# Zero multiplies in two stands of TensorE, and one down projection moved, in a fused attention and expert layer

### What is the reference?

```python
x = x + attention(layernorm(x))            # 16 heads, two softmax maps each, causal
h = layernorm(x)
scores = sigmoid(h @ router_weight.T)      # top 2 of 16 experts, from 2 of 4 groups
h1 = einsum('th,ehi->tei', h, w_up)
routed = einsum('tei,eih->th', relu(h1)**2 * combine[:, :, None], w_down)
shared = relu(h @ shared_up)**2 @ shared_down
x = x + routed + shared
```

### What does the change do?

A new function issues a number of matmuls of an identity with a tile of zeros, 512 columns each. Nothing reads their result. It is called in two places: 16 of them in the last but one step of attention, before the third batch's rows are turned, into the bank that these turns write; and 40 of them in the experts' block, before the first sorted group is turned, again into the bank that the turns write. There the shared expert's last down projection, `down(3)`, is also moved ahead of the zeros and of `turn_in(0)`.

```diff
+def keep_busy(pe, K, ps, n):
+
+    for _ in range(n):
+        pe.matmul(ps, K.ident_b[:, :], K.zeros_b[:, 0:512], start=True, stop=True)
...
                     if n == 4 and i == STEPS - 2:
                         wait_slot(pe, "rows", LATE, 0)
+                        keep_busy(pe, K, pair_of("rows", LATE)[0], 16)
                         for c in range(KC):
                             turn_rows(pe, D, K, pair_of("rows", LATE)[c], LATE, c)
...
             pe.wait_ge(M.owners_ready, 1)
             packs = [pe.value_load(M.owner[0:1, j:j + 1], min_val=0, max_val=NE ** D.PACK - 1) for j in range(D.PACKS)]
+            down(3)
+            keep_busy(pe, K, M.ps_t[0][:, :], 40)
             turn_in(0)
-            down(3)
             pe.wait_ge(M.shared_added, 2 * B)
```

### What did one profiled run look like?

The page is one execution under the profiler, slowest core; times in us unless marked ns, Lnnn a source line. Parts: engine busy times, 40 slices in busy tenths (PEclk is TensorE's granted clock), DMA queues, the critical chain, the costliest instruction groups (busy, mean ns, idle before and its releaser), DMA issues. The chain is left out here.

```text
span 560.7 us, 11203 instructions
## 1 busy us (share of the span) xinstructions
PE 460.8 (82%) x3883; PEld 303.1 (54%) x3883; DVE 374.3 (67%) x690; ACT 308.4 (55%) x485; POOL 281.3 (50%) x522
## 2 busy tenths in 40 slices
PE   1899999999999998999989997889765469998700
PEld 0688444444444544545544553569654469888700
DVE  5684887888898888867898646485984034444415
ACT  2354147687877777766787657476344015466400
POOL 8000025767788677756576464316336003666630
PEclk9999659999999999979999898689978687999955
DMA  7077817666535833534353100002112423442139
GB/s 226 0 266 158 294 51 221 193 210 215 150 111 149 216 93 106 155 98 126 88 126 94 32 3 2 0 6 91 58 42 90 134 75 111 151 144 93 62 111 338
DMA packets 62245, 68.53 MB, mean 122 GB/s; under 512 B 7644, under 2 KB 47858, under 8 KB 62193
## 3 DMA queue, kind: packets, MB, share of 16 engines
q1 hardware_dynamic: 56736, 58.34, 35.2%
q0 software_dynamic: 3792, 8.43, 4.3%
q10 hardware_dynamic: 1664, 1.07, 0.6%
HBM read 35.74 MB, written 33.50 MB: 124 GB/s over the span
## 5 line engine op out<-in xcount | busy, mean ns | idle before, releaser
L1086 ACT ACTIVATE attend_probs<-ps_slot 128x1024 f32<-128x1024 f32 x160 | 163.6, 1023 | 75.6 <-PE ps_slot L1262 75.3
L992 POOL TENSOR_SCALAR_AFFINE_SELECT attend_probs<-attend_probs 128x512 f32<-128x512 f32 x128 | 79.9, 637 | 90.6 <-ACT attend_probs L1086 90.0
L1284 PE MATMUL ps_slot<-k_ring,q_ring 24*128 24x384 f32 (+3 forms) x512 | 86.8, 398 | 7.8 <-ACT attend_probs L1086 7.2
L1324 PE MATMUL attend_ps_pv<-attend_probs,v_ring 128*17 128x512 f32 (+3 forms) x1024 | 92.2, 458 | 0.0
L1159 DVE TENSOR_REDUCE attend_neg_max<-ps_slot 128x2 f32<-128x1024 f32 x64 | 77.9, 1221 | 21.3 <-PE ps_slot L1298 21.1
L1262 PE MATMUL ps_slot<-q_ring,k_ring 26*128 26x384 f32 (+3 forms) x512 | 84.6, 389 | 2.7 <-DVE attend_neg_max L1159 2.1
L1262 PEld LDWEIGHTS ps_slot<-q_ring,k_ring 26*128 26x128 f32 x512 | 43.0, 195 | 66.3 <-issue 38.9
L1165 DVE TENSOR_REDUCE attend_neg_max<-ps_slot 128x2 f32<-128x768 f32 x64 | 59.8, 935 | 12.9 <-PE ps_slot L1298 12.6
L1298 PE MATMUL ps_slot<-mask_b,ident_b 128*128 128x256 bf16 (+1 forms) x320 | 60.4, 274 | 0.0
L1284 PEld LDWEIGHTS ps_slot<-k_ring,q_ring 24*128 24x128 f32 x512 | 44.3, 201 | 18.0 <-ACT attend_probs L1086 12.2
L1534 POOL DMA_INDIRECT sorted_rows<-attn,experts_pos x32 | 32.4, 1013 | 28.1 <-DVE experts_pos L1703 19.1
(11 more groups left out here) (303 smaller groups left out, 1051.9 us busy)
## 6 DMA issues: line engine op xcount, KB each, us to landing
q_ring<-q_halves SPq DMA_DIRECT2D x64, 96.0 KB
k_ring<-k_halves SPq DMA_DIRECT2D x64, 96.0 KB
sorted_rows<-zeros_b SPq DMA_DIRECT2D x15, 387.0 KB, 4.2
experts_rows<-sorted_rows SPq DMA_DIRECT2D x11, 516.0 KB, 3.8
q_halves<-ffn_h SPq DMA_DIRECT2D x8, 512.0 KB, 4.3
k_halves<-ffn_h SPq DMA_DIRECT2D x8, 512.0 KB, 5.0
values<-v_stage SPq DMA_DIRECT2D x4, 544.0 KB, 6.0
v_ring<-values SPq DMA_DIRECT2D x32, 68.0 KB, 3.3
```

The source lines that it names most:

```text
L992: pool.affine_select(out=view, in_=view, pattern=[[0, SH], [1, P]], compare_op=ALU.is_ge, fill=0.0, base=0, channel_multiplier=-1).then_in ...
L1086: act.activation(M.probs[:, unit_at(i, n)], slot("s", i, n)[:, :, :], ACT.Exp).then_inc(M.exp_done, 1)
L1284: pe.matmul(ps[:, b, col:col + (tile + 1) * P], ring_rows(K.q_ring, i, b, g, rows, tile * P, P), ring_rows(K.k_ring, i, b, g, rows, 0, (ti ...
L1324: ins = pe.matmul(M.ps_pv[0][32 * s:32 * s + VW, kb * P:T], K.v_ring[:, i % VRING, kb, g, :], M.probs[:, unit_at(i, n), b, col:col + T - k ...
```

### What were the times without the change?

| | before |
|---|---|
| median of 3 runs (lowest to highest) | 566.19 us (563.38 to 570.16) |
| time of the profiled execution | 562.4 us |
| span of the profiled execution | 560.7 us |
| TensorE matmul busy | 460.8 us (82%), 3883 instructions |
| VectorE busy | 374.3 us (67%) |
| ScalarE busy | 308.4 us (55%) |
| GpSimd busy | 281.3 us (50%) |
| mean granted TensorE clock | 0.897 |

### What happened to the run time?

New time over old: 0.9858, so faster.

| | before | after |
|---|---|---|
| median (lowest to highest) | 566.27 us (562.07 to 573.73, 20 executions) | 558.64 us (554.17 to 565.59, 20 executions) |
| ratio of after to before | | 0.9858, 95% interval 0.9825 to 0.9890 |
| profiled execution, its span | 562.4 us, 560.7 us | 557.0 us, 555.3 us |
| TensorE matmul busy | 460.8 us | 467.0 us |
| mean granted TensorE clock | 0.897 | 0.915 |

The kernel became 7.6 us faster by the medians. The two traces show only 5.4 us of that, because single executions of either kernel spread over some 12 us and the traced one of before was among its shortest.

What follows compares the result with a forecast made beforehand. TensorE at half clock was taken to set the end of attention, with all later work hanging on it. About 5.5 us less 0.4 there, plus 2, perhaps 3, at the experts, was put at about 8.5 us: 557.5 us, range 550 to 564.

Steps and rivals of the forecast that it cites:

- First stand: End of attention: 16 zero matmuls fill TensorE's 3.24 us idle time; full clock then takes about 5.5 us off, less 0.4.
- 0.4 of overrun: End of attention: 0.4 us to be taken off the 5.5 us gain, beside 3.7 us of zeros in 3.24 us idle.
- floor of about 12.5 us: End of attention: 18 us from 344.7 to 362.6 fall to about 12.5, where ScalarE's exponentials begin to set the pace.
- The moved projection takes 6.1 us: Second idle stretch, 13.60 us: the last down projection runs inside it from 432.1, takes about 6.1 us, ends near 438.5.
- The forty zeros need 9.2 us: Second idle stretch: forty zero matmuls after the moved projection take 9.2 us more, to 447.7.
- 6 us of the gain are spent again: Second idle stretch: rows are there at 441.77 but the zeros run to 447.7, which spends 6 us of the gain.
- First expert product 2 us earlier: Experts' block: first expert product at 451 against 452.87 before, 2 us off.
- perhaps 1 more from the clock of the first groups: First expert groups: perhaps 1 us more off if their clock rises.
- The other side: Both idle stretches: zeros do not hold the clock, experts start some 8 us later, 574 us; slower by over 1%: 0.07.
- Together about 8.5 us: Whole kernel: the gains at both idle stretches together, about 8.5 us off, for 557.5 us.

### Why was the prediction right?

The main cause is TensorE's granted clock at the end of attention. Before, TensorE stands idle for 3.24 us there, ahead of the transposes of the third batch's rows, and behind the stand the clock is 0.71 for 2.3 us and then 0.50 (the 1.2 GHz level) for 8 us, on the path that sets the end of attention. With the stand filled by multiplies of zeros the clock is 1.00 (2.4 GHz) for some 7 us, and the stretch from these transposes to the start of the experts takes 16.24 us in place of 20.49: 4.25 us less, where the medians are 7.6 us apart. It is 16.2 in all three traces with full-length zeros in that stand, and 20.5 to 21.4 in all five without. With the 16 multiplies cut to 32 columns each, 2.67 us of the stand stayed idle, the clock was at 0.50 again, and the stretch took 20.52 us. About 0.9 us of the 4.25 is given back in the shared expert, where a later stand of 3.17 us now has the half clock behind it. The second stand, with the last down projection moved into it and the 40 zeros behind, gives about 3.4 us (stretch from the experts' start to the first product of the fourth group: 111.80 us on average in four traces without that part, which spread from 109.92 to 113.35, and 107.95 and 108.90 in two with it). The sum is about 6.8 us; the 0.8 us left to the medians are not accounted for, and single traces of kernels whose executions spread over 12 us cannot settle them.

The Trainium skill's page "TensorE: Matmul & The Clock Gate", Part 1: The HAM clock gate, says that "the default state is throttled, and activity releases the throttle". The traces agree, with operands of zeros too: the clock behind the stand is 0.50 when it is left empty and 1.00 when zeros fill it. What made the clock fall some 7 us later, with TensorE busy, they leave open.

Point by point:

- *First stand, 5.5 us less 0.4 of overrun, so 5.1.* The mechanism was right, the size too large: 4.25 us, less 0.9 given back later. The forecast let the clock hold to the end of attention, down to a floor of about 12.5 us that ScalarE's exponentials would set. That floor was not reached: the work took 13.7 us (344.20 to 357.90). ScalarE was busy 5.00 of the first 5 us, but from 350 us on it waited for TensorE again, for 0.58 and then for 2.85 us, and in between, some 7 us behind the stand, the clock fell once more. It was 0.67 over the 5 us that hold most of the last products with the values, and these took 4.04 us in place of 3.61. The overrun was smaller than feared: the rows were ready at 343.91 and were transposed from 344.20.
- *The moved projection takes 6.1 us.* It took 8.4 us, from 428.22 to 436.63. The 6.1 us were read from the end of the turns on, in a place where it ran at mostly full clock (6.5 us from its first row); at its new place it follows 4.03 us of idle time and runs its first 5 us at half clock.
- *The forty zeros need 9.2 us, and 6 us of the gain are spent again.* They took 8.4 us behind the projection, 0.216 us each, and with them the turn of the first sorted rows came 16.83 us behind the projection's start in place of 9.91 without: 6.9 us spent. The shorter zeros made up for only a part of the longer projection.
- *First expert product 2 us earlier, perhaps 1 more from the clock of the first groups.* From the experts' start to that product it took 87.7, 89.4, 89.4 and 88.6 us in the four traces without the second stand's part and 87.9 and 87.1 with it: 1.2 us less on average, though the ranges overlap. The first three groups took 22.2, 23.9, 23.9 and 22.2 us without and 21.0 and 20.8 with: 2.2 us. So the later groups gave more than the earlier start, not the other way round; that the sum of 3 was right to 0.4 is luck.
- *The other side, zeros that do not hold the clock, 574 us.* This did not happen: the zeros of the second stand ran at 1.00, and behind those of the first it was 1.00 too.
- *Together about 8.5 us.* The terms as they stand there add to 7.1, or 8.1 with the "perhaps 1 more". The measured 7.6 us lies between, but by a first part that was too large and a second that was a little too small.

What the forecast did not draw from its own 6 us is that the second stand might do better without its zeros. With the whole change but for the 40 zeros the kernel took 554.02 us (four executions) against 558.64. The same step without zeros in the first stand gave only 0.8 us (560.56 against 561.37, four executions on one side), so the size of that cost, 2 us by the traces, is not settled. What is shown is its make-up: with the first stand filled, the 40 zeros delay the first expert product by 6.8 us and the first three groups are then 4.7 us shorter (20.97 us in place of 25.67, of which 20 us ran at 0.50); with it empty, 4.6 us and 3.0 us.

### What carries over to other kernels?

Where an engine's clock depends on what it did just before, look behind each stand for rows of the same shape that last twice as long, and ask whether the engine sets the end there; if it does, useless work that just fills the stand can pay. Fill it no further than the wait lasts: 16 multiplies of 0.22 us in a stand of 3.24 us made the next work start under 0.2 us later, 40 of them held ready rows back for 6.9 us. Follow the gain to the end of the kernel: of 4.25 us, 0.9 was lost again behind a later stand. Move real work into the stand first, and price it at the clock that it will have there, not at the one where it stood.

### What did the runs show of the hardware?

- The clock can fall without a stand. In the kernel after it was 1.00 with TensorE busy 4.89 of 5 us, and 0.67 in the 5 us that followed, in which TensorE was busy all the time. It fell while the last products with the values ran; no run shows why.
- Stands of one length do not always have the same clock behind them: a stand of 3.16 to 3.17 us had 1.00 behind it in four traces with the first stand empty and 0.50 or 0.51 in three with it filled. One of 3.19 us had 0.50 behind it in a trace with the first stand empty in which all came 5 us later, so the filling alone does not decide it; what does is not shown.
- Full clock is not carried far: after 8.4 us of zeros at 1.00, the stretch that began 6.4 us behind them was at 0.67. In between TensorE was idle for 2.29 us.
- One program does not get the same clock each time. Two traces of the unchanged kernel agreed in the first stretch to 0.01 us and differed by 3.4 us in the second: from 445.0 us on, behind the turn of the first sorted rows, the clock was 1.00 for 4.9 us in one and 0.75 over 7.0 us in the other. Its executions spread over 12 us. The Trainium skill's page "TensorE: Matmul & The Clock Gate", Part 1: The HAM clock gate, says that the number of multiplies run at half clock differs from run to run in one kernel, and these traces agree.
